# The products with gamma and beta made in the feed-forward stage and passed through DRAM

**Profile.** The page is one execution under the profiler, slowest core; times in us unless marked ns, Lnnn a source line. Parts: engine busy times, 40 slices in busy tenths (PEclk is TensorE's granted clock), DMA queues, the critical chain, the costliest instruction groups (busy, mean ns, idle before and its releaser), DMA issues.

```text
span 642.3 us, 10478 instructions
## 1 busy us (share of the span) xinstructions
PE 604.5 (94%) x3342; PEld 522.5 (81%) x3342; DVE 476.5 (74%) x1088; ACT 428.2 (67%) x1023; POOL 304.3 (47%) x244
## 2 busy tenths in 40 slices
PE   7799999999799999999999999999999999999661
PEld 5688888888679889888988888898888889898550
DVE  6545556543888778878998788899878889987546
ACT  4333444534788687677978777798877869887440
POOL 1000000000155654554689655468965547897454
PEclk9999999999899999999999999999999999999896
DMA  8330121020497789886678888857798895879840
GB/s 257 117 130 33 66 98 65 1 73 20 143 231 221 192 229 254 219 225 173 172 197 249 258 228 207 232 154 208 241 265 222 208 246 140 222 229 262 215 115 33
DMA packets 72501, 113.28 MB, mean 176 GB/s; under 512 B 11136, under 2 KB 50176, under 8 KB 70400
## 3 DMA queue, kind: packets, MB, share of 16 engines
q1 hardware_dynamic: 72016, 112.30, 63.2%
q10 hardware_dynamic: 432, 0.33, 0.2%
HBM read 66.40 MB, written 46.20 MB: 175 GB/s over the span
## 4 chain that ended last, share of the span: by engine, by line
PE 73%; DMA 13%; DVE 5%; POOL 3%; ACT 3%; SPq 2%; issue 1%; ACTq 0%; POOLq 0%
PE bank L1012 28%; PE down_ps L1012 13%; PE down_ps L1162 10%; DMA p_scratch<-probs 7%; PE down_ps L1072 7%; PE bank L1041 6%; PE bank L1039 6%; DMA probs<-p_scratch 4%; POOL pT_lo L565 3%; DMA raw<-in_wgu 2%; DVE probs L945 2%; PE bank L1123 2%; SPq L481 1%; ACT pT_hi L709 1%; DVE wgu_lo L802 1%
## 5 line engine op out<-in xcount | busy, mean ns | idle before, releaser
L565 POOL TENSOR_TENSOR pT_lo<-probs,pT_hi 128x512 fp32r<-128x512 f32 x160 | 204.3, 1297 | 86.9 <-ACT pT_hi L709 86.4
L699 ACT ACTIVATE probs<-probs,least 128x512 f32<-128x512 f32 (+3 forms) x256 | 141.0, 553 | 35.9 <-DVE least L930 35.6
L930 DVE CUSTOM_DVE_ANT_0 probs<-bank,mask 128x512 f32<-128x512 f32 (+3 forms) x256 | 116.0, 484 | 25.6 <-PE bank L1012 23.5
L577 POOL TENSOR_TENSOR probs<-probs,inv 128x1024 f32<-128x1024 f32 (+1 forms) x32 | 47.0, 1468 | 142.5 <-DVE inv L938 142.4
L709 ACT ACTIVATE pT_hi<-probs 128x512 fp32r<-128x512 f32 x160 | 95.9, 625 | 23.0 <-DMA probs<-p_scratch 17.5
L945 DVE STREAM_TRANSPOSE probs<-probs 128x2048 f32<-128x2048 f32 (+1 forms) x64 | 95.5, 1493 | 0.3 <-POOL probs L577 0.3
L1162 PE MATMUL down_ps<-wo_lo,cT_hi 128*128 128x256 f32 x256 | 73.9, 289 | 6.1 <-DVE cT_lo L970 6.0
L1162 PE MATMUL down_ps<-wo_hi,cT_hi 128*128 128x256 f32 x256 | 72.4, 283 | 0.0
L1162 PE MATMUL down_ps<-wo_hi,cT_lo 128*128 128x256 f32 x256 | 72.3, 283 | 0.0
L1012 PE MATMUL down_ps<-pT_lo,v_hi 128*128 128x512 f32 x160 | 65.9, 412 | 5.6 <-POOL pT_lo L565 5.4
L1012 PE MATMUL bank<-kT_lo,qT_hi 128*128 128x384 f32 (+1 forms) x192 | 66.0, 344 | 3.8 <-DVE least L930 3.3
(11 more groups left out here) (143 smaller groups left out, 1376.4 us busy)
## 6 DMA issues: line engine op xcount, KB each, us to landing
p_scratch<-probs SPq DMA_DIRECT2D x16, 1024.0 KB, 4.4
probs<-p_scratch SPq DMA_DIRECT2D x64, 256.0 KB, 4.9
p_scratch<-probs SPq DMA_DIRECT2D x16, 768.0 KB, 6.7
probs<-p_scratch SPq DMA_DIRECT2D x64, 192.0 KB, 4.0
inv_b<-i_scratch SPq DMA_DIRECT2D x32, 256.0 KB, 5.1
p_scratch<-probs SPq DMA_DIRECT2D x16, 512.0 KB, 3.1
probs<-p_scratch SPq DMA_DIRECT2D x64, 128.0 KB, 4.6
p_scratch<-probs SPq DMA_DIRECT2D x16, 256.0 KB, 4.7
```

What stands on the lines that cost most here:

```text
L565: nc.gpsimd.tensor_tensor(lo[:].rearrange("p (a n) -> p a n", a=BLOCKS), turned(t, j), f32(hi[:]).rearrange("p (a n) -> p a n", a=BLOCKS), ...
L577: nc.gpsimd.tensor_tensor(p, p, factor, ALU.mult).then_inc(probs_made, 1)
L699: nc.scalar.activation(p, p, ACT.Exp, bias=least[:, u, g:g + 1], scale=-1.0, accum_out=total[:, n * T + t, g:g + 1]).then_inc(exp_done, 1)
L930: nc.vector.tensor_tensor_reduce(out=head_of(t, g), in0=ps[:, 0:(t + 1) * P].rearrange("p (k i) -> p k i", i=BLOCK), in1=mask_of(t), scale ...
```

**Timings so far.**

| what | value |
|---|---|
| median of 3 runs | 646.54 us |
| the profiled execution | 644.08 us, its span 642.3 us |
| TensorE busy | 604.5 us (94%) |
| VectorE busy | 476.5 us (74%) |
| ScalarE busy | 428.2 us (67%) |
| GpSimd busy | 304.3 us (47%) |
| SiLU of the first row's g (L638) | starts at 87.89 us, 1.03 us |
| SiLU of the last row's g (L638) | starts at 157.71 us, 1.03 us |
| first read-back of turned probabilities in the chain (L481) | issued at 182.96 us |
| last instruction of VectorE (L901) | starts at 639.10 us, 0.83 us |

**Reference program.**

```python
x = L0_attn_x                                   # 4 x 512 x 256
xn = _layernorm(x, axis=-1)
s = _L0_attn_ref(xn, Wq, bq, ..., gamma, beta)  # below
g = _silu(_L0_ffn_ref(xn, w_gate_up, w_down))   # 4 x 512 x 256
return x + s * g

# the end of _L0_attn_ref
y = gelu(ctx @ Wo + bo)
r = xn + y
return (r - mean(r)) * rsqrt(var(r) + 1e-05) * gamma + beta
```

**Modification.** GpSimd, idle in the feed-forward stage but for four roots, now makes beta * g + x (in place of the x row in SBUF) and gamma * g for each row. These two and xn are stored in DRAM and loaded back in the attention, in place of g and x. The last passes of a row are then z * (gamma g) + (beta g + x), two in place of four, and VectorE's second normalisation of x is gone. The load of row 3's x takes the place of row 0's and now follows the store of beta * g + x of row 0.

```diff
 VECTOR_ORDER = """
-vl0@0 tt0 ql0+ va2@0 ql1+ xn@3 ya0-@0 nm-@1 cl0- ...
+vl0@0 tt0 ql0+ va2@0 ql1+ ya0-@0 nm-@1 cl0- ...
 POOL_ORDER = """
-pl2.2-- pl1.0-- pl1.1-- out2-@3 pl0.0-- res-@2 out3-@3 out4-@3 out5-@3 no1- root-@2 out6-@3 no0- pl3.0- pl3.2-
-pl3.1- pl3.3- out0-@2 out1-@2 out7-@3 pl2.0- pl2.1-
+pl2.2-- pl1.0-- pl1.1-- out2-@3 pl0.0-- res-@2 out3-@3 no1- root-@2 no0- pl3.0- pl3.2-
+pl3.1- pl3.3- out0-@2 out1-@2 pl2.0- pl2.1-
...
+        def store_normed(b):
+            sp.wait_ge(xn_made, T + b)
+            sp.dma_start(xn_v[b], xn[:]).then_inc(xn_stored, 16)
+
+        def store_scaled(b):
+            sp.wait_ge(beta_chain, 2 * T * (b + 1))
+            sp.dma_start(x_made_v[b], x_rows[:, row_at(b) * T:(row_at(b) + 1) * T, :]).then_inc(x_stored, 16)
+            sp.wait_ge(g_scaled, b + 1)
             sp.dma_start(g_v[b], g_out[:]).then_inc(g_stored, 16)
...
         for step in SP_STEPS:
             kind, n = step[0], step[1]
+            if step == LAST_STORE:
+                store_scaled(B - 1)
...
             elif kind == "LX":
                 if n:
                     sp.wait_ge(out_made, 2 * n)
-                sp.dma_start(x_b[:], x_v[n]).then_inc(x_b_in, 16)
+                    sp.wait_ge(res_made, n)
+                sp.wait_ge(xn_stored, 16 * (n + 1))
+                sp.wait_ge(x_stored, 16 * B)
+                sp.wait_ge(g_stored, 16 * B)
+                sp.dma_start(xn_b[:], xn_v[n]).then_inc(xn_b_in, 16)
                 sp.dma_start(g_b[:], g_v[n]).then_inc(g_b_in, 16)
+                sp.dma_start(x_b[:], x_made_v[n]).then_inc(x_b_in, 16)
...
+        def scaled(b):
+
+            pool.wait_ge(g_made, b + 1)
+            pool.wait_ge(const_in, 32)
+            pool.wait_ge(xn_made, T + b)
+            for t in range(T):
+                i = 2 * (b * T + t)
+                row = x_rows[:, row_at(b) * T + t, :]
+                pool.wait_ge(beta_chain, i)
+                nc.gpsimd.tensor_tensor(beta_part[:], g_out[:, t, :], beta_row, ALU.mult).then_inc(beta_chain, 1)
+                pool.wait_ge(beta_chain, i + 1)
+                nc.gpsimd.tensor_tensor(row, row, beta_part[:], ALU.add).then_inc(beta_chain, 1)
+            pool.wait_ge(beta_chain, 2 * T * (b + 1))
+            nc.gpsimd.tensor_tensor(g_out[:], g_out[:], gamma_row.rearrange("p (a n) -> p a n", a=1).to_broadcast([P, T, D]),
+                                    ALU.mult).then_inc(g_scaled, 1)
+
         for b in range(1, B):
             root1(b)
+            scaled(b - 1)
+        scaled(B - 1)
...
-            other, how = ((over_tiles(gamma_row), ALU.mult), (over_tiles(beta_row), ALU.add),
-                          (g_b[:, tiles], ALU.mult), (x_b[:, tiles], ALU.add))[op]
+            other, how = ((g_b[:, tiles], ALU.mult), (x_b[:, tiles], ALU.add))[op]
...
             r = res[:, t, :]
-            for i, (other, op) in enumerate(((gamma_row, ALU.mult), (beta_row, ALU.add), (g_b[:, t, :], ALU.mult))):
-                nc.gpsimd.tensor_tensor(r, r, other, op).then_inc(tile_chain_pool, 1)
-                pool.wait_ge(tile_chain_pool, 3 * n + i + 1)
+            pool.wait_ge(x_b_in, 16 * B)
+            nc.gpsimd.tensor_tensor(r, r, g_b[:, t, :], ALU.mult).then_inc(tile_chain_pool, 1)
+            pool.wait_ge(tile_chain_pool, n + 1)
             nc.gpsimd.tensor_tensor(r, r, x_b[:, t, :], ALU.add).then_inc(tile_out_pool, 1)
...
-            nc.vector.scalar_tensor_tensor(r, r, mv3[:, t, 0:1], gamma_row, ALU.subtract, ALU.mult).then_inc(tile_scaled, 1)
-            dve.wait_ge(tile_scaled, done + 1)
-            nc.vector.scalar_tensor_tensor(r, r, rstd3[:, t:t + 1], beta_row, ALU.mult, ALU.add).then_inc(tile_scaled, 1)
-            dve.wait_ge(tile_scaled, done + 2)
-            nc.vector.tensor_tensor(r, r, g_b[:, t, :], ALU.mult).then_inc(tile_scaled, 1)
-            dve.wait_ge(tile_scaled, done + 3)
-            nc.vector.tensor_tensor(r, r, x_b[:, t, :], ALU.add).then_inc(tile_out_dve, 1)
+            nc.vector.scalar_tensor_tensor(r, r, mv3[:, t, 0:1], g_b[:, t, :], ALU.subtract, ALU.mult).then_inc(tile_scaled, 1)
+            dve.wait_ge(tile_scaled, DVE_TILES.index(t) + 1)
+            nc.vector.scalar_tensor_tensor(r, r, rstd3[:, t:t + 1], x_b[:, t, :], ALU.mult, ALU.add).then_inc(tile_out_dve, 1)
```

More of the change, by code:

```diff
@@ L65 @@
 m2.3 m1.2 m1.3 cl2- m0.1 m0.0 tt2 ri1 m0.2 st-@1 m0.3 ri2 ql2+ va1@0 va3@0 vl1@0 ri0 tt1 cl1- vl3@0 va0@0 kl+
-vl0@0 tt0 ql0+ va2@0 ql1+ xn@3 ya0-@0 nm-@1 cl0- vl2@0 m3.0+ ql3+ m3.1+ m3.2+ m3.3+ c3 ri3+ ya1-@0 tt3+ cl3
+vl0@0 tt0 ql0+ va2@0 ql1+ ya0-@0 nm-@1 cl0- vl2@0 m3.0+ ql3+ m3.1+ m3.2+ m3.3+ c3 ri3+ ya1-@0 tt3+ cl3
 m2.0+ m2.1+ c2 m1.1+ m1.0+ m2.2+
@@ L168, with build @@
 UNIT_OF = {u: i for i, u in UNIT_AT.items()}
-def build(nc, x, wq, wk, wv, wo, wgu, wd, bqkv, rows, ident_in, mask_in, g_scratch, p_scratch, i_scratch, out):
+def build(nc, x, wq, wk, wv, wo, wgu, wd, bqkv, rows, ident_in, mask_in, g_scratch, x_scratch, xn_scratch, p_scratch, i_scratch, out):
     ctx = ExitStack()
@@ L195, in build @@
     out_v = out.rearrange("b (t p) d -> b p t d", p=P)
-    g_v = g_scratch.rearrange("b (t p) d -> b p t d", p=P)
+    g_v, x_made_v, xn_v = (a.rearrange("b (t p) d -> b p t d", p=P) for a in (g_scratch, x_scratch, xn_scratch))
     wq_s = pair("wq", [P, DC, H * E])
@@ L233, in build @@
     g_out = sb("g_out", [P, T, D], F32, early)
+    beta_part = sb("beta_part", [P, D], F32, early)
     early.close()
@@ L309, in build @@
     down_done, g_made, g_stored = sem("down_done"), sem("g_made"), sem("g_stored")
-    g_free = sem("g_free")
+    g_scaled, beta_chain = sem("g_scaled"), sem("beta_chain")
+    x_stored, xn_stored, xn_b_in = sem("x_stored"), sem("xn_stored"), sem("xn_b_in")
     proj_done, proj_hi, proj_split = sem("proj_done"), sem("proj_hi"), sem("proj_split")
@@ L324, in build @@
     tile_y = sem("tile_y")
-    x_b_in, g_b_in, xn_b_made, gelu_done, res_made = (
-        sem("x_b_in"), sem("g_b_in"), sem("xn_b_made"), sem("gelu_done"), sem("res_made"))
+    x_b_in, g_b_in, gelu_done, res_made = (
+        sem("x_b_in"), sem("g_b_in"), sem("gelu_done"), sem("res_made"))
     stats3_done, aggr3_done, var3_made, rstd3_made, z_made, out_made, out_stored, pool_chain = (
@@ L387, in build, with row_at @@
     DVE_TILES = (1, 0)
+    LAST_STORE = ("R", 0, T - 1)
+    def row_at(b):
+        return b - 1 if b else B - 2
     def raw_view(k, at):
@@ L432, in _ @@
         load_piece(1)
-        sp.sem_inc(g_free, 1)
         load_tokens(1)
@@ L442, in _ @@
         sp.wait_ge(x_in, 32)
-        sp.wait_ge(xn_made, T)
-        load_tokens(3)
         def load_attention(k):
@@ L449, in load_attention @@
                 sp.dma_start(raw_view(k, at), src).then_inc(attn_in[k % RAW_SLOTS], 16)
-        def store_g(b):
-            sp.wait_ge(g_made, b + 1)
+        def store_normed(b):
[5 more added lines that the diff above has]
+            sp.wait_ge(g_scaled, b + 1)
             sp.dma_start(g_v[b], g_out[:]).then_inc(g_stored, 16)
-            sp.wait_ge(g_stored, 16 * b + 16)
-            sp.sem_inc(g_free, 1)
+        store_normed(0)
         load_attention(3)
         load_attention(4)
-        store_g(0)
+        store_normed(1)
+        store_scaled(0)
+        sp.wait_ge(x_stored, 16)
+        load_tokens(3)
         load_attention(5)
+        store_normed(2)
         load_attention(6)
-        store_g(1)
+        store_scaled(1)
         load_attention(7)
+        store_normed(3)
         sp.wait_ge(part_split, ALL_PARTS)
         sp.dma_start(mask[:], mask_in).then_inc(mask_in_sem, 16)
-        store_g(2)
-        store_g(3)
+        store_scaled(2)
         sp.wait_ge(down_done, B)
@@ L492, in _ @@
                     sp.wait_ge(ctx_scaled, use - INV_BUFFERS)
+                else:
+                    sp.wait_ge(xn_stored, 16 * B)
                 sp.dma_start(inv_b[use % INV_BUFFERS][:].rearrange("p q g -> p (q g)"),
@@ L528, in _ @@
         root_of_first_row(1)
+        def scaled(b):
[12 more added lines that the diff above has]
+                                    ALU.mult).then_inc(g_scaled, 1)
         for b in range(1, B):
             root1(b)
-        def over_tiles(row):
-            return row.rearrange("p (a n) -> p a n", a=1).to_broadcast([P, T // 2, D])
+            scaled(b - 1)
+        scaled(B - 1)
         def residual(b):
             pool.wait_ge(gelu_done, b + 1)
-            pool.wait_ge(xn_b_made, b + 1)
+            pool.wait_ge(xn_b_in, 16 * b + 16)
             nc.gpsimd.tensor_tensor(res[:], res[:], xn_b[:], ALU.add).then_inc(res_made, 1)
@@ L555, in work @@
                 if op:
-                    pool.wait_ge(pool_chain, b * 6 + i)
+                    pool.wait_ge(x_b_in, 16 * b + 16)
+                    pool.wait_ge(pool_chain, b * 2 + i)
                 ins = nc.gpsimd.tensor_tensor(res[:, tiles], res[:, tiles], other, how)
-                ins.then_inc(pool_chain if op < 3 else out_made, 1)
```

(28 more changed lines are left out.)

**Forecast.** TensorE was taken to bound the attention (busy 129.71 of 130 us). From 646.5 us, 4.2 off the last row's end, 0.5 off for slack and 0.5 added costs gave 642.3 us; range 639.5 to 645.2, 8 times in 10.

**Effect.** The kernel now needs 0.74% more time.

The changed kernel takes 652.14 us (median of 20 runs) against 647.07 us for the kernel before (20 runs beside it): a ratio of 1.0074, with a 95% interval of 1.0055 to 1.0094. It is 0.7% slower, where 0.6% faster was forecast. The profiled executions lie further apart than the medians (spans 652.7 and 642.3 us; the profiled execution of before took 644.08 us, 3 us under its median, and that of the change 654.49 us, 2.4 us over it), so of the 10.4 us between the two traces about half is the luck of two single executions. The traces show where time goes; sizes are taken from the timed runs where these can tell. TensorE's granted clock (1.00 is 2.4 GHz) is no rival cause: its mean over a run has a median of 0.981 in the 20 runs of the change and of 0.980 in the 40 runs of the kernel before beside the experiments.

The account below looks back on a forecast made before the run.

Parts of the forecast that it names:

- The end of the last row: After TensorE has finished, fewer passes in the last row's serial tiles save 1.6 + 0.9 + 1.7 = 4.2 us.
- the last of the costs: Stolen VectorE cycles where both engines work on res, and 0.5 MB more to load per row, may cost 0 to 1 us.
- whatever GpSimd and VectorE save there is slack: In the attention, passes leaving GpSimd and the second normalisation leaving VectorE are mostly slack, worth 0 to 1 us.
- The two stores of the last feed-forward row: After the last feed-forward row's passes, both stores land by about 173 us, before the first transposed read-back at 183.
- GpSimd's passes in the feed-forward stage: Each feed-forward row adds 8.6 us on GpSimd, fitting narrowly before the next root, wanted about 12 us after the SiLU.
- The strongest way to the other side: GpSimd's 34 us in the feed-forward slows VectorE's splits and roots; TensorE waits some 2 us in three rows, near 648.5 us.

**Why the prediction was wrong.**

The forecast was 642.3 us, 0.6% faster; the change is 0.7% slower, 652.14 against 647.07 us.

- **The main cause** is one 512 KB load for each attention row, that of normalised x, issued together with the two others right ahead of transfers that TensorE is about to need. Without it the changed kernel took 645.67 us where the kernel before took 645.52; the kernel before with such a load and nothing else took 652.78 against 646.65 us; and with the same load issued one period later the changed kernel took 646.17 against 646.65 us. So it is the third load on top of two others in the one queue, not its bytes. With three loads in the group, the store of turned probabilities behind them and its read-back were 6.0 to 7.7 us apart, where two loads left 4.8 to 6.2; over the four rows that is 27 to 28 us against 21 to 23. The end of the last row did get shorter by 4.2 us, so everything added cost about 9 us together: this load 4 to 7, the stores and passes below the rest.
- **The step that failed** is the last of the costs: that 0.5 MB more to load for each row, together with the cycles stolen from VectorE, would cost 0 to 1 us. The load alone costs 4 to 7 us (4.3 by taking it out of the change; 1.15%, 7.4 us, interval 5.0 to 9.9, by adding it to the kernel before). The forecast had looked at TensorE's busy share, 129.71 of 130 us in the middle, and concluded that whatever GpSimd and VectorE save there is slack. That held as far as the runs tell: with the costs taken out the kernel gained 3.4 us, no more than the end of the last row gives. But the price of the load came from no measurement of a transfer. A TensorE that is never idle says only that its inputs come in time, not by how much; in the kernel before ScalarE already waited 17.5 us for read-backs, and DMA had 13% of the chain of waits. With the change it was 38.9 us and 22%.
- **The two stores of the last feed-forward row** were said to land by about 173 us, before the first read-back matters. Their data were ready at 166.9 and 169.3 us, but the list places them behind the first store of turned probabilities, and they were issued at 170.47 and 171.44 us, into its landing, and landed at about 176.4 and 178.2 us. The next store of turned probabilities, begun at 176.86, was read back at 187.17, 10.3 us later, where it was 8.1 before. That the two stores did this is not shown: with them moved away it was still 9.7 us. With these stores moved away alone the kernel took 649.42 us against 645.52, perhaps 2 us less than the change; the intervals overlap, so their share is open.
- **GpSimd's passes in the feed-forward stage** were said to fit narrowly ahead of the next row's root, and the sum has no price for them but the stolen cycles in the 0 to 1 us above. They took 9.4 us a row, not 8.6. The root behind the first row came late (its input was ready at 61.22 us, it began at 64.45), but it ended at 65.92 us, ahead of its use by VectorE at 68.09. Still the passes were not free: from the first row's SiLU to the last row's the stage took 105.7 us in all four kernels measured with them and 104.5 us in all four without, 1.2 us.
- **The strongest way to the other side** was that these passes slow VectorE's splits and TensorE waits some 2 us in each of three rows, 6 us. The mechanism exists but is a fifth of that, 1.2 us, and it was not the one that decided: with the passes cut to 4 columns alone the kernel took 652.15 us against 645.52, no less than the change. So the forecast named the right direction as a possibility, by a way that was not the cause.
- **The end of the last row** came out as forecast, step by step: 1.6, 0.9 and 1.7 us, 4.2 us in all. With the third load, the late stores and the full passes all taken out, the kernel took 642.12 us against 645.52, 3.4 us less. That this is close to the forecast time does not bear the forecast out: it took three edits to reach it.

**What to carry to other kernels.**

Precomputing on an idle engine and passing the result through DRAM moves work from an engine to a queue, so price the queue first: look at which transfer stands next behind the new one, and how long its consumer can wait. A busy share of 100% on TensorE does not say that its inputs have slack; look at what the engines that feed it wait for, and at how long the store and load in front of them take to land. When a load must be added, do not add it to a group of loads with an urgent store behind it: here taking it out of a group of three and issuing it alone a period later was worth 0.8%, as much as the whole change had cost.

**What the hardware showed unexpectedly.**

A VectorE pass with two operands in SBUF was held until a long GpSimd pass, begun just before it, had ended. The timeline of the change, VectorE and then GpSimd:

```profile
62.51 2.54 DVE L852 TENSOR_TENSOR hidT_lo<-hid,hidT_hi 128x512 fp32r<-128x512 f32 x1 [0.70 <-ACT hidT_hi L670]
```

```profile
62.08 2.42 POOL L564 TENSOR_TENSOR g_out<-g_out,rowc 128x1024 f32<-128x1024 f32 x1
```

The subtraction takes 0.69 us elsewhere. Here GpSimd's pass ends at 64.50 us and VectorE's at 65.05 us, 0.55 us later. The same happened in the next row (97.72, 2.55 us, beside a GpSimd pass at 97.30), and there TensorE's product waited 0.27 us for the result. The Trainium skill, page "SBUF — State Buffer", section "SBUF: two separate sides", states that the port pair the two engines share is an exclusive lock held for the whole instruction, so that the later one blocks and does not merely slow down; the trace agrees with its two numbers above, 2.54 us against 0.69. In this case one long GpSimd pass delayed VectorE by more than the short ones did: beside the passes of 0.74 us the same subtraction took 0.69 to 0.82 us.
